# A mixture-of-experts block: expert chunks of 512, 512 and 256 tokens in place of 256, and the down product accumulated step by step

## The chip, the core and the metric

One program runs on one core of a Trainium2 chip. The core has five engines with queues of their own: TensorE (PE, with its weight loads shown apart as PEld), VectorE (DVE), ScalarE (ACT), GpSimd (POOL) and SyncE (SP, which here only issues transfers). The metric is the device time of one execution in microseconds, less is better.

## The reference, cut to what matters

`x` is 8192 tokens of 256 features. The block is a mixture of experts, an attention with a feed-forward part, and the same mixture of experts again:

```python
x = x + 0.5 * _L0_ffn_ref(_layernorm(x, axis=-1), router_w, wg, wu, wd)
x = x + _L0_attn_ref(_layernorm(x, axis=-1), ...)
x = x + 0.5 * _L0_ffn_ref(_layernorm(x, axis=-1), router_w, wg, wu, wd)
```

In `_L0_ffn_ref` each token goes to two of 8 experts, and each expert takes at most 1280 tokens (`disp`, rows that are not filled are zero):

```python
disp = disp[:, :capacity]                                   # 8 x 1280 x 256
g = jnp.einsum('ecd,edf->ecf', disp, wg)                    # 8 x 1280 x 1024
u = jnp.einsum('ecd,edf->ecf', disp, wu)
eo = jnp.einsum('ecf,efd->ecd', jax.nn.silu(g) * u, wd)     # 8 x 1280 x 256
gathered = eo[se, jnp.minimum(pos, capacity - 1)]
contrib = gathered * (sw * keep.astype(x.dtype))[:, None]
out = jnp.zeros_like(xf).at[st].add(contrib)
```

All of it is in float32. The change touches only the three products and what moves data for them.

## The kernel before

`Program.build` runs `route_first` (normalise, router), `experts(0, ...)`, `attention` and `experts(1, ...)`. Each call of `experts` (from here a turn) first chooses and inverts the routing (`choose`, `invert`), and after a barrier starts five streams of instructions, one for each engine: `pool()`, `sp()`, `pe()`, `act()`, `dve()`. The order on each engine is as it is written there, and semaphores tie them together. `experts` is what the change touches.

Precision: every operand of the three products is cut into a leading part (`dT`, `wg`, `act`) and what is left (`dT_low`, `wg_low`, `act_low`), and `product` (L580 to L584) issues three float32r matmuls for each pair of blocks: lead with lead, lead with low, low with lead. Each matmul has a weight load of its own, with 128 x 128 weights.

Tiling: each expert's 1280 slots are taken in `CH` = 5 chunks of `W` = 256 slots, 40 chunks in a turn. For a chunk:

- `gather(n)` (POOL, L686) fetches the rows of the chunk, 128 to each indirect transfer, into `d`.
- `prepare(n)` (PE, L586) transposes them into bank 6 or 7; ACT copies them out as `dT` (L635), DVE makes `dT_low` (L667).
- a chunk has `R` = 4 steps. In a step PE makes 2 of the 8 blocks of 128 hidden features, for the gate (L618, bank 0 or 1) and for `wu` (bank 2 or 3): for each of the two, 2 blocks x 2 halves of the 256 input features x 3 = 12 matmuls with 256 columns of `dT`. Gate and `wu` of a step fill one bank of 512 columns each, and the two banks of each are used in turn. PE may write the gate bank again once DVE has read it (`gate_used`), and the other once DVE has multiplied (`h_ready`).
- on the step's 512 columns follow: tanh (ACT, L657), `(tanh + 1) * gate` (DVE, L677), times `u` (DVE, L680), the leading part `act` (ACT, L660), the rest `act_low` (DVE, L683). From here on "the chain".
- `down(s, n)` (PE, L595) makes the product with `W_d` for one tile of 128 slots: 8 hidden blocks x 3 = 24 matmuls with 256 columns of `wd` and `act` as weights. `down(0, n)` stands behind the first step of chunk n + 1, `down(1, n)` behind its second step, and behind that `prepare(n + 2)`. `act` is held for two whole chunks, and the sums have banks 4 and 5, one for each chunk in turn.
- `out(n)` (ACT, L637) scales the sums into `eo`, and `add(n)` (POOL, L693) adds them to the total in HBM with indirect transfers.

Weights: SP loads 1 MB of the next expert at a time into `stage`, and `pool_cut` (POOL, L542) makes lead and low of it; three such cuts for each expert but the first, in the second to fourth chunk of the expert before, 21 in a turn, 42 in all while the experts' products run.

## Time and profile before

| | |
|---|---|
| median of 3 runs | 3478.57 us (3476.78 to 3479.32) |
| profiled execution, its own time | 3475.64 us |
| its span | 3473.8 us |
| experts' products, turn 0 | 243.8 to 948.5 us of the span |
| experts' products, turn 1 | 2764.0 to 3464.9 us |
| PE busy, whole span | 3088.7 us (89%) |
| DVE, ACT, POOL busy | 2409.5, 1410.1, 1661.0 us |

The profiled execution is 2.93 us below the median. What lies between its time and its span is 1.84 us. Times in the rows are microseconds from the span's start. A PE row's duration is the time of one matmul from start to end, and neighbours overlap: what a matmul costs in a stream is the distance from start to start. The granted TensorE clock has two levels in the rows, 1.00 (2.4 GHz) and 0.50 (1.2 GHz); a mean in between is a stretch that had both.

### The profile page before, as it was taken

The numbers are of one execution on the slowest core, as the hardware profiler recorded it, in microseconds if no ns is written. First come the engines' busy times: TensorE is split into PE (matmuls) and PEld (weight loads), VectorE is DVE, ScalarE is ACT, GpSimd is POOL, SyncE is SP. The second block draws the span as 40 slices with busy tenths as digits, with TensorE's granted clock in tenths as the row PEclk, the third lists the DMA queues.
The fourth block names the chain that finished last, engine by engine and source line by source line (L and its number), as shares of the span: only waits on it lengthen the run. The fifth ranks groups of instructions, "written<-read, shape, count | busy, mean of one in ns | idle before, by whom it ended". The sixth has DMA issues, their size and how long they took to land. (4 is left out here: it accounts for less than half of the span.)

```text
span 3473.8 us, 93417 instructions
## 1 busy us (share of the span) xinstructions
PE 3088.7 (89%) x38298; PEld 2697.6 (78%) x38300; DVE 2409.5 (69%) x5265; ACT 1410.1 (41%) x2992; POOL 1661.0 (48%) x1800
## 2 busy tenths in 40 slices
PE   8449999999956999999999999999884499999998
PEld 8339999999934777777777777777663499999998
DVE  6756666666448888888888888887646566666664
ACT  2053333333323455555554554554440533333333
POOL 2115555555266565565555555654212145555552
PEclk9999999999967999999999999999995599999999
DMA  6602222222100000000000000000001022232221
GB/s 205 179 25 65 67 68 68 67 68 56 25 22 9 18 19 19 19 19 19 18 21 18 19 19 19 16 13 13 14 17 43 25 67 67 67 68 67 68 56 24
DMA packets 122631, 154.42 MB, mean 44 GB/s; under 512 B 27873, under 2 KB 108385, under 8 KB 122081
## 3 DMA queue, kind: packets, MB, share of 16 engines
q1 hardware_dynamic: 82608, 97.03, 8.9%
q0 software_dynamic: 30720, 42.62, 7.5%
q10 hardware_dynamic: 8880, 8.79, 0.7%
q8 instruction: 308, 5.05, 0.6%
q14 instruction: 115, 0.93, 0.1%
HBM read 101.34 MB, written 55.45 MB: 45 GB/s over the span
## 5 line engine op out<-in xcount | busy, mean ns | idle before, releaser
L683 DVE TENSOR_TENSOR act_low<-th,act 128x512 fp32r<-128x512 f32 x320 | 392.7, 1227 | 223.6 <-ACT act L660 223.6
L660 ACT ACTIVATE act<-th 128x512 fp32r<-128x512 f32 x320 | 202.3, 632 | 631.8 <-DVE th L680 631.8
L583 PE MATMUL bank<-dT,wg 128*128 128x256 f32 x1280 | 368.7, 288 | 3.0 <-DVE dT_low L667 3.0
L583 PE MATMUL bank<-wd,act 128*128 128x256 f32 x1280 | 360.5, 282 | 2.1 <-DVE act_low L683 1.8
L583 PE MATMUL bank<-dT,wu_low 128*128 128x256 f32 x1280 | 361.6, 282 | 0.0
L583 PE MATMUL bank<-dT_low,wu 128*128 128x256 f32 x1280 | 361.1, 282 | 0.0
L583 PE MATMUL bank<-dT_low,wg 128*128 128x256 f32 x1280 | 361.1, 282 | 0.0
L583 PE MATMUL bank<-dT,wu 128*128 128x256 f32 x1280 | 360.7, 282 | 0.0
L583 PE MATMUL bank<-dT,wg_low 128*128 128x256 f32 x1280 | 360.6, 282 | 0.0
L583 PE MATMUL bank<-wd_low,act 128*128 128x256 f32 x1280 | 360.4, 282 | 0.0
L583 PE MATMUL bank<-wd,act_low 128*128 128x256 f32 x1280 | 359.4, 281 | 0.0
L677 DVE SCALAR_TENSOR_TENSOR th<-th,bank 128x512 f32<-128x512 f32 x320 | 218.2, 682 | 139.1 <-ACT th L657 139.1
L1000 PE MATMUL bank<-h2T,w_fc 128*128 128x128 f32 x2048 | 282.9, 287 | 3.4 <-ACT h2T L1126 0.6
L186 POOL TENSOR_SCALAR ro<-ro 128x8 f32<-128x8 f32 x64 | 13.6, 213 | 556.3 <-DVE ro L1266 556.3
L700 POOL DMA_INDIRECT tmp_x<-eo,source x80 | 127.8, 1597 | 315.8 <-ACT eo L642 303.6
L700 POOL DMA_INDIRECT out<-eo,source x80 | 127.3, 1591 | 315.7 <-ACT eo L642 303.5
L657 ACT ACTIVATE th<-bank 128x512 f32<-128x512 f32 x320 | 191.6, 599 | 193.4 <-PE bank L583 193.2
L689 POOL DMA_INDIRECT d<-tmp_xn,source x160 | 186.9, 1168 | 165.1 <-POOLq L571 96.2
L1000 PEld LDWEIGHTS bank<-h2T,w_fc 128*128 128x128 f32 x2048 | 246.8, 194 | 23.6 <-issue 12.5
L680 DVE TENSOR_TENSOR th<-th,bank 128x512 f32<-128x512 f32 x320 | 220.0, 688 | 45.8 <-PE bank L583 42.9
L583 PEld LDWEIGHTS bank<-dT,wg 128*128 128x128 f32 x1280 | 242.3, 189 | 3.8 <-DVE dT_low L667 3.8
L583 PEld LDWEIGHTS bank<-wd,act 128*128 128x128 f32 x1280 | 241.0, 188 | 2.9 <-DVE act_low L683 2.9
(269 smaller groups left out, 8730.2 us busy)
## 6 DMA issues: line engine op xcount, KB each, us to landing
stage<-in_wg SPq DMA_DIRECT2D x16, 1024.0 KB, 4.9
stage<-in_wu SPq DMA_DIRECT2D x16, 1024.0 KB, 5.0
stage<-in_wd SPq DMA_DIRECT2D x16, 1024.0 KB, 5.4
x<-in_x SPq DMA_DIRECT2D x16, 512.0 KB, 5.4
tmp_xn<-xn ACTq DMA_DIRECT2D x16, 512.0 KB, 6.0
x<-tmp_x SPq DMA_DIRECT2D x64, 128.0 KB, 2.1
out<-x SPq DMA_DIRECT2D x64, 128.0 KB, 1.7
tmp_xn<-xn SPq DMA_DIRECT2D x64, 128.0 KB, 1.9
```

The costliest lines, as they stand in the source:

```text
L186: self.own_pool.done(g.tensor_scalar(out, in_, scale, eps, ALU.mult, ALU.add))
L583: m = nc.tensor.matmul(out, left[x].bitcast(F32R), right[y].bitcast(F32R), start=first and n == 0, stop=last and n == 2)
L657: nc.scalar.activation(th[q][:, :], self.bank[:, q, :], ACT.Tanh, scale=0.5).then_inc(tanh, 1)
L660: nc.scalar.activation(act_[par][0][:, 2 * r:2 * r + 2, :].rearrange("p f w -> p (f w)").bitcast(F32R), th[q][:, :], ACT.Copy).then_inc(ac ...
L677: v.scalar_tensor_tensor(th[q][:, :], th[q][:, :], 1.0, self.bank[:, q, :], ALU.add, ALU.mult).then_inc(gate_used, 1)
L680: v.tensor_tensor(th[q][:, :], th[q][:, :], self.bank[:, 2 + q, :], ALU.mult).then_inc(h_ready, 1)
L683: v.tensor_tensor(rest.bitcast(F32R), th[q][:, :], lead, ALU.subtract).then_inc(act_ready, 1)
L689: nc.gpsimd.indirect_dma_start(out=d[n % 2][:, s, :], out_offset=None, in_=self.dram["xn"][:, :], in_offset=bass.IndirectOffsetOnAxis(ap=s ...
L700: nc.gpsimd.indirect_dma_start(out=self.dram[total][:, :], out_offset=bass.IndirectOffsetOnAxis(ap=self.source[:, n * S + s:n * S + s + 1] ...
L1000: m = pe_.matmul(bank[:, no, f * P:(f + 1) * P], self.w_fc[:, k, fb * P:(fb + 1) * P], h2T[:, k, :], start=k == 0, stop=k == KD - 1)
```

## The change

- An expert's 1280 slots are taken in three chunks of 512, 512 and 256 (256, 512, 512 for the first expert), 24 chunks in a turn. `S` is the number of 128-slot tiles in a chunk.
- A step still fills one gate bank and one `wu` bank of 512 columns. In a chunk of 512 it is one hidden block (`count` = 1) with 512 columns in each matmul, 6 matmuls for each of the two, and the chunk has 8 steps. In a chunk of 256 the step is what it was.
- The product with `W_d` is made for each step: `down` takes the step's `act` block and adds its part to the sums of all tiles of the chunk, which lie in banks 4 and 5 together. Each step has 12 of its matmuls, with 256 columns, as before on average. It stands two steps behind the step that made `act` (three for the first step of a chunk, whose part comes together with that of the second).
- `act` and `act_low` are rings of four buffers of one step each, in place of two whole chunks. ACT waits for `down` of four steps before.
- The transposes of a chunk go to banks 6 and 7 together, in the middle of the chunk before, 8 for a chunk of 512.
- The sums of one chunk only fit the banks: the first `down` of a chunk waits until `out` of the chunk before is done (`eo_ready`).
- POOL cuts one of the next expert's three weights in each of the three chunks; the cut of `wg` and `wu` waits for the last `wu` product only, that of `wd` for the last `down`.
- Each turn begins with a chunk of 256. `attention`, `choose`, `invert` and `route_first` stay as they are.

The diff, cut to its core (`S` tiles of a chunk, `t` the step's number in the turn, `r` in its chunk):

```diff
-        nc, v, W = self.nc, self.nc.vector, 256
-        CH, S = CAP // W, W // P
-        CHUNKS = E * CH
-        R = FB // 2
+        nc, v = self.nc, self.nc.vector
+        chunks = [(e, S) for e in range(E) for S in ((2, 4, 4) if e == 0 else (4, 4, 2))]
+        CHUNKS, PER, STEPS, RING = len(chunks), 3, E * CAP * FB // (P * 4), 4
+        tile0 = [sum(S for _, S in chunks[:n]) for n in range(CHUNKS + 1)]
+        step0 = [FB // 4 * t for t in tile0]
...
-                    nc.gpsimd.wait_ge(u_mm, R * (n0 + (e - 1) * CH))
-                    nc.gpsimd.wait_ge(down_mm, n0 + (e - 1) * CH)
+                    nc.gpsimd.wait_ge(down_mm if parts[k][0] == "wd" else u_mm, t0 + step0[(e - 1) * PER])
...
-            d = [sb(f"d{u}", [P, S, WIDE]) for u in range(2)]
-            dT = [pair(f"dT{u}", [P, KD, W]) for u in range(2)]
-            act_ = [pair(f"act{u}", [P, FB, W]) for u in range(2)]
+            d = [sb(f"d{u}", [P, 4, WIDE]) for u in range(2)]
+            dT = [pair(f"dT{u}", [P, KD, 512]) for u in range(2)]
+            act_ = [pair(f"act{u}", [P, 512]) for u in range(RING)]
...
+            def middle(n, r):
+                return n + 1 < CHUNKS and r == (step0[n + 1] - step0[n]) // 2
...
-                    nc.tensor.wait_ge(rows_here[par], 16 * S * ((n0 + n) // 2 + 1))
-                    need(nc.tensor, dT_ready, n0 + n - 1)
+                    par, S = n % 2, chunks[n][1]
+                    nc.tensor.wait_ge(rows_here[par], upto(n))
+                    need(nc.tensor, dT_ready, n0 + n)
                     for s in range(S):
                         for k in range(KD):
-                            t = nc.tensor.transpose(self.bank[:, 6 + par, k * W + s * P:k * W + (s + 1) * P], d[par][:, s, k * P:(k + 1) * P], self.c("ident"))
+                            t = nc.tensor.transpose(self.bank[:, 6 + k, s * P:(s + 1) * P], d[par][:, s, k * P:(k + 1) * P], self.c("ident"))
+                def up(n, e, S, r, t):
+                    par, q, W, count = n % 2, t % 2, S * P, 4 // S
+                    for bank, wt, k_wt, free, signal in ((q, wg, 0, gate_used, g_mm), (2 + q, wu, 1, h_ready, u_mm)):
+                        nc.tensor.wait_ge(weights_ready, wt0 + 3 * e + k_wt + 1)
+                        need(nc.tensor, free, t0 + t - 1)
+                        for f in range(count):
+                            for k in range(KD):
+                                fb = count * r + f
+                                m = product(self.bank[:, bank, f * W:(f + 1) * W], [w[:, k, fb * P:(fb + 1) * P] for w in wt[e % 2]], [x[:, k, 0:W] for x in dT[par]],
+                                            k == 0, k == KD - 1)
+                        m.then_inc(signal, 1)
+
+                def down(n, e, S, r, t):
+
+                    W, count = S * P, 4 // S
+                    if r == 0:
+                        need(nc.tensor, eo_ready, n0 + n)
                         nc.tensor.wait_ge(weights_ready, wt0 + 3 * e + 3)
-                    for f in range(FB):
-                        if s == 0 and f % 2 == 0:
-                            nc.tensor.wait_ge(act_ready, R * (n0 + n) + f // 2 + 1)
-                        m = product(self.bank[:, 4 + par, s * D:(s + 1) * D], [t[:, f, s * P:(s + 1) * P] for t in act_[par]], [t[:, f, :] for t in wd[e % 2]],
-                                    f == 0, f == FB - 1)
-                    if s == S - 1:
-                        m.then_inc(down_mm, 1)
+                    nc.tensor.wait_ge(act_ready, t0 + t + 1)
+                    for f in range(count):
+                        fb = count * r + f
+                        for s in range(S):
+                            at = f * W + s * P
+                            m = product(self.bank[:, 4 + s // 2, s % 2 * D:(s % 2 + 1) * D], [x[:, at:at + P] for x in act_[t % RING]], [w[:, fb, :] for w in wd[e % 2]],
+                                        fb == 0 and s % 2 == 0, fb == FB - 1 and s % 2 == 1)
...
+                late = []
+                for n, e, S, r, t in steps():
+                    if r == 0:
+                        nc.tensor.wait_ge(dT_ready, n0 + n + 1)
+                    up(n, e, S, r, t)
+                    if middle(n, r):
+                        prepare(n + 1)
+                    late.append((n, e, S, r, t))
+                    while late and late[0][4] + (3 if late[0][3] == 0 else 2) <= t:
+                        down(*late.pop(0))
...
+                    if n > 0 and r == 2:
+                        out(n - 1)
+                    if middle(n, r - 1):
+                        leading(n + 1)
...
+                    need(nc.scalar, down_mm, seen - RING)
...
-                    if e + 1 < E and 1 <= step <= 3:
-                        pool_cut(e + 1, step - 1)
+                    if e + 1 < E:
+                        pool_cut(e + 1, step)
```

How PE's instructions stand, turn 0, at the last product with `wu` before a `down`. Before, chunk 1 (the names are written, moving operand, weights):

```order
L583 MATMUL bank<-dT_78,wu_32 128x256
L583 MATMUL bank<-dT_low,wu_32 128x256
L583 MATMUL bank<-dT_78,wu_low 128x256
L583 MATMUL bank<-wd_36,act_80 128x256
L583 MATMUL bank<-wd_low,act_80 128x256
L583 MATMUL bank<-wd_36,act_low 128x256
```

And now, chunk 1, a chunk of 512:

```order
L591 MATMUL bank<-dT_78,wu_32 128x512
L591 MATMUL bank<-dT_low,wu_32 128x512
L591 MATMUL bank<-dT_78,wu_low 128x512
L591 MATMUL bank<-wd_36,act_84 128x256
L591 MATMUL bank<-wd_low,act_84 128x256
L591 MATMUL bank<-wd_36,act_low 128x256
```

The matmuls of the gate and of `wu` are twice as wide and half as many; those of `down` are as they were, and 12 of them stand behind nearly every step, where 24 stood behind two of four.

How ACT's instructions stand around the sums of a chunk (`eo`) and the copy of the next transposes (`dT`). Before, chunk 1:

```order
L642 ACTIVATE eo0_86<-bank,share 128x256 x2
L634 ACTIVATE share<-d0_74 128x2
L635 ACTIVATE dT0_76<-bank 128x512
L657 ACTIVATE th0_84<-bank 128x512
L660 ACTIVATE act1_82<-th0_84 128x512
```

And now, chunk 2:

```order
L658 ACTIVATE eo1_91<-bank,share 128x256 x4
L670 ACTIVATE th0_88<-bank 128x512
L673 ACTIVATE act2_84<-th0_88 128x512
L670 ACTIVATE th1_89<-bank 128x512
L673 ACTIVATE act3_86<-th1_89 128x512
L670 ACTIVATE th0_88<-bank 128x512
L673 ACTIVATE act0_80<-th0_88 128x512
L649 ACTIVATE share<-d1_75 128x4
L650 ACTIVATE dT1_78<-bank 128x1024
```

The sums are four copies in a row ahead of the tanh of the third step, and the copy of `dT`, twice as wide, has moved three steps behind them.

How POOL's instructions stand at the start of a turn. Before:

```order
L689 DMA d0_74<-tmp_xn,source 128x264 x2
L689 DMA d1_75<-tmp_xn,source 128x264 x2
L689 DMA d0_74<-tmp_xn,source 128x264 x2
L689 DMA d1_75<-tmp_xn,source 128x264 x2
L548 CAST wg1_30<-stage_40 128x2048
L550 TENSOR_TENSOR wg1_low_31<-stage_40,wg1_30 128x2048
```

And now:

```order
L701 DMA d0_74<-tmp_xn,source 128x264 x2
L701 DMA d1_75<-tmp_xn,source 128x264 x4
L701 DMA d0_74<-tmp_xn,source 128x264 x4
L549 CAST wg1_30<-stage_40 128x2048
L551 TENSOR_TENSOR wg1_low_31<-stage_40,wg1_30 128x2048
```

The first cut stands one chunk earlier: it waits for the third gather only, which waits for the first chunk's `dT`.

## Rows read from the trace of the kernel before

**Rows 1.** Page: busy time of each engine; PE and its clock in 40 slices.

```profile
PE 3088.7 (89%) x38298; PEld 2697.6 (78%) x38300; DVE 2409.5 (69%) x5265; ACT 1410.1 (41%) x2992; POOL 1661.0 (48%) x1800
...
PE   8449999999956999999999999999884499999998
...
PEclk9999999999967999999999999999995599999999
```

**Rows 2.** Windows of the two turns: us, busy us (instructions) per engine, clock, DMA.

```profile
243.80:948.50 704.70, 703.52 (x5916) 702.91 (x5916) 434.25 (x519) 252.13 (x477) 357.25 (x196) 1.00 0.27 60
2764.00:3464.90 700.90, 699.73 (x5903) 699.12 (x5902) 434.14 (x519) 251.92 (x477) 355.52 (x194) 1.00 0.27 60
```

**Rows 3.** Line L583, the products' matmuls: what ended PE's idle time (us, times).

```profile
its engine sat idle before it (us, times) until:
  DVE dT_low L667: 6.8, 4
  DVE act_low L683: 4.7, 6
```

**Rows 4.** Timeline of PE: start us, us, instruction; 66 matmuls from first to last.

```profile
604.12 0.28 PE L583 MATMUL bank<-dT_low,wg 128*128 128x256 f32 x1
...
611.95 0.28 PE L583 MATMUL bank<-dT_low,wu 128*128 128x256 f32 x1
```

**Rows 5.** Timeline of PE at the lower clock; 22 matmuls from first to last.

```profile
244.14 0.41 PE L583 MATMUL bank<-dT_low,wg 128*128 128x256 f32 x1
...
248.83 0.41 PE L583 MATMUL bank<-dT,wu_low 128*128 128x256 f32 x1
```

**Rows 6.** Timeline of PE in attention: runs of plain float32 matmuls, clock 1.00.

```profile
1322.08 2.05 PE L1000 MATMUL bank<-h2T,w_fc 128*128 128x128 f32 x16
...
1499.79 2.75 PE L1011 MATMUL bank<-w_p,aT 128*128 128x256 f32 x12
...
1502.60 1.88 PE L902 MATMUL bank<-w_qk,hT 128*128 128x512 f32 x4
```

**Rows 7.** Lines L1000, L1011, L902: duration ns of one matmul, least/median/most.

```profile
L1000 PE MATMUL bank<-h2T,w_fc x2048: 275/275/579, 1130.9 to 2612.2; 128*128 128x128 f32 x187
...
L1011 PE MATMUL bank<-w_p,aT x1024: 379/379/795, 1140.6 to 2615.5; 128*128 128x256 f32 x171
...
L902 PE MATMUL bank<-w_qk,hT x256: 592/592/1062, 981.1 to 2411.6; 128*128 128x512 f32 x128
```

**Rows 8.** Timeline of DVE, turn 0, at the end of a cut of weights and behind it.

```profile
475.70 2.99 DVE L683 TENSOR_TENSOR act_low<-th,act 128x512 fp32r<-128x512 f32 x1 [0.70 <-ACT act L660]
478.61 0.67 DVE L677 SCALAR_TENSOR_TENSOR th<-th,bank 128x512 f32<-128x512 f32 x1
479.31 0.69 DVE L680 TENSOR_TENSOR th<-th,bank 128x512 f32<-128x512 f32 x1
480.70 0.69 DVE L683 TENSOR_TENSOR act_low<-th,act 128x512 fp32r<-128x512 f32 x1 [0.70 <-ACT act L660]
...
486.48 0.68 DVE L677 SCALAR_TENSOR_TENSOR th<-th,bank 128x512 f32<-128x512 f32 x1
487.34 0.69 DVE L680 TENSOR_TENSOR th<-th,bank 128x512 f32<-128x512 f32 x1 [0.17 <-PE bank L583]
488.73 0.69 DVE L683 TENSOR_TENSOR act_low<-th,act 128x512 fp32r<-128x512 f32 x1 [0.70 <-ACT act L660]
489.33 0.68 DVE L677 SCALAR_TENSOR_TENSOR th<-th,bank 128x512 f32<-128x512 f32 x1
```

**Rows 9.** Timeline of POOL, the same stretch.

```profile
471.21 1.91 POOL L548 CAST wd<-stage 128x2048 fp32r<-128x2048 f32 x1
473.21 4.93 POOL L550 TENSOR_TENSOR wd_low<-stage,wd 128x2048 fp32r<-128x2048 f32 x1
```

**Rows 10.** Line L683: duration ns of one, least/median/most; page: its mean.

```profile
L683 DVE TENSOR_TENSOR act_low<-th,act x320: 691/693/3003, 250.7 to 3460.2; 128x512 fp32r<-128x512 f32 x160
...
L683 DVE TENSOR_TENSOR act_low<-th,act 128x512 fp32r<-128x512 f32 x320 | 392.7, 1227 | 223.6 <-ACT act L660 223.6
```

**Rows 11.** Timeline of ACT: the sums of one chunk, and the leading part of `dT`.

```profile
481.13 0.84 ACT L642 ACTIVATE eo<-bank,share 128x256 f32<-128x256 f32 x2 [0.46 <-PE bank L583]
481.86 0.20 ACT L634 ACTIVATE share<-d 128x2 f32<-128x2 f32 x1
481.95 0.60 ACT L635 ACTIVATE dT<-bank 128x512 fp32r<-128x512 f32 x1
```

**Rows 12.** Timeline of PE, the last `down`: the gap between its halves.

```profile
3460.55 0.28 PE L583 MATMUL bank<-wd,act_low 128*128 128x256 f32 x1
3460.95 0.38 PE L583 MATMUL bank<-wd,act 128*128 128x256 f32 x1
```

More of the change, by code:

```diff
@@ L514, in experts @@
     def experts(self, turn, total, rows, cols):
-        nc, v, W = self.nc, self.nc.vector, 256
-        CH, S = CAP // W, W // P
-        CHUNKS = E * CH
-        R = FB // 2
+        nc, v = self.nc, self.nc.vector
[3 more added lines that the diff above has]
+        step0 = [FB // 4 * t for t in tile0]
+        tiles_of = [sum(S for _, S in chunks[q::2]) for q in range(2)]
         with ExitStack() as tmp:
@@ L533, in experts @@
             eo_kept = [self.sem(f"ex_eo_kept{q}") for q in range(2)]
-            wt0, n0 = turn * 3 * E, turn * CHUNKS
-            HALF = CHUNKS // 2
+            wt0, n0, t0 = turn * 3 * E, turn * CHUNKS, turn * STEPS
+            upto = lambda n: 16 * (turn * tiles_of[n % 2] + sum(S for _, S in chunks[n % 2:n + 1:2]))
             def sp_load(e, k):
@@ new lines, in pe @@
+                prepare(0)
+                late = []
[8 more added lines that the diff above has]
+                        down(*late.pop(0))
+                for step in late:
+                    down(*step)
@@ L643, in out @@
+                    need(nc.scalar, eo_kept[par], upto(n) - 16 * chunks[n][1])
+                    for s in range(chunks[n][1]):
+                        at = tile0[n] + s
+                        o = nc.scalar.activation(eo_sb[par][:, s, :], self.bank[:, 4 + s // 2, s % 2 * D:(s % 2 + 1) * D], ACT.Copy, scale=self.share[:, at:at + 1])
                     o.then_inc(eo_ready, 1)
                 leading(0)
[L646 to L660 removed]
@@ new lines, in act @@
+                for n, e, S, r, t in steps():
+                    if n > 0 and r == 2:
+                        out(n - 1)
+                    if middle(n, r - 1):
+                        leading(n + 1)
+                    q, seen = t % 2, t0 + t + 1
+                    nc.scalar.wait_ge(g_mm, seen)
+                    need(nc.scalar, act_ready, seen - 2)
+                    nc.scalar.activation(th[q][:, :], self.bank[:, q, :], ACT.Tanh, scale=0.5).then_inc(tanh, 1)
+                    nc.scalar.wait_ge(h_ready, seen)
+                    need(nc.scalar, down_mm, seen - RING)
+                    nc.scalar.activation(act_[t % RING][0][:, :].bitcast(F32R), th[q][:, :], ACT.Copy).then_inc(act_lead, 1)
```

108 lines of the change are left out of this document (35 added, 73 removed).

## The prediction

> **What bounds the kernel now.** First I read the page. PE is busy 89% of the span, and two stretches of its 40 slices, one in each turn of the experts, stand at 9 with the clock at its upper level [rows 1]. The windows of these two stretches say it exactly: in 704.70 and 700.90 us PE is busy for 703.52 and 699.73 us, while DVE has 434, ACT 252 and POOL 357 [rows 2]. The third view says whether PE is kept waiting inside them: before the products' matmuls it waited 6.8 us for `dT_low` and 4.7 us for `act_low` in both turns together, PE and its weight loads added up, and for nothing else [rows 3]. So both turns are bound by the rate at which PE issues these matmuls. Everything else there (DVE, ACT, POOL, the gathers) is cover, and attention in the middle is not touched. The question is what one matmul costs, and the change is worth what it takes from that.
>
> **What a matmul costs.** A row's duration (0.28 us) is not it, since neighbours overlap. From the first row of a stream to the one 66 matmuls on, 604.12 to 611.95, it is 7.83 / 66 = 0.1186 us for 256 columns [rows 4]. At the lower clock the same matmul took (248.83 - 244.14) / 22 = 0.2132 us [rows 5], which is 256 columns at 1.2 GHz and nothing more. At 2.4 GHz the columns alone would then take 0.1066 us; the stream pays 0.0120 us above it. Attention's plain float32 matmuls, also with 128 x 128 weights each, show what that excess is. For a run I take its length less one duration [rows 6, 7], over the count less one: 128 columns (2050 - 275) / 15 = 118 ns, 256 columns (2750 - 379) / 11 = 215.5 ns, 512 columns (1880 - 592) / 3 = 429 ns. The last two are proportional to the columns, at twice the time of a column in the experts' kind, and the first is not: it would be 107 and is 118, the very number of the experts' matmul, whose columns also take 107. So what I read is a floor of some 118.5 ns for a pair of weight load and matmul, which vanishes under any matmul whose columns take 213 ns.
>
> **The change, part by part.**
>
> *Wider matmuls.* A turn has 7680 / 2 = 3840 matmuls for gate and `wu`: 40 chunks x 4 steps x 24. Four of an expert's five parts of 256 slots now go in chunks of 512. So in both turns 6144 matmuls of 256 columns become 3072 of 512. Removed: 6144 x 0.1186 = 728.7 us. Added: 3072 x the cost of a float32r matmul with 512 columns, which no row shows. Its columns take 0.2132 us by the lower-clock row, which has the same length in time. Bounds from the nearest rows: 0.2132 (nothing on top) gives 655.0 us; 0.1186 x 2 = 0.2372 (all of it proportional) gives 728.7. I take 0.2155, the row of attention that has the same stream time under the same clock and one weight load [rows 6]: 662.0 us. Gain 728.7 - 662.0 = 66.7 us, between 73.7 and 0. All of it is on the path, since PE has no idle time to fall into.
>
> *Down.* 3840 matmuls of 256 columns in both turns, the same form and number: 0. Writing four interleaved sums in place of one costs nothing that a row shows. The gap at the last `down`, 0.40 instead of 0.12 us [rows 12], goes, because `down` of two older steps now stands between the last `wu` product and the last `act_low`: -0.3 in each turn, -0.6 us.
>
> *Transposes.* As many as before (320); PE changes between the two kinds 32 times less, at some hundredths of a microsecond: -1, taken as 0 to -2.
>
> *The first chunk of a turn.* POOL's first cut moves forward by a chunk. While POOL works on weights, DVE's `act_low` is held: 2.99 us in place of 0.69 [rows 8], and it ends 0.6 us behind POOL's subtraction, which ran to 478.14 [rows 9]. At the start PE has only three `up` steps of 2.85 us ahead of it, and the gate of the fourth waits for the second step's `L677` behind such a held `act_low`. Some 1 us a turn (between 0 and 2.5): +2 us.
>
> *New waits.* The first `down` of a chunk waits for `out`. Behind it on PE stands everything. From the end of the chunk's last `down` PE has two steps of 512 to do, 2 x 12 x 0.2155 = 5.2 us. ACT needs four copies, 2 x 0.84 = 1.7 us [rows 11], perhaps one `act` ahead of them, 0.6 us. Slack 2.9 us: 0, and if this cover were gone, each of 48 chunks would pay what is missing. The tanh behind `out` starts 0.4 us late; PE needs its bank a step and a half later: 0. The copy of `dT` is twice as wide, ACT 1.2 us from 0.60 [rows 11] and DVE 1.4 (512 columns take it 0.69 [rows 8]), in the middle of a chunk, with four steps to go before PE needs them (two in a chunk of 256): 0. ACT's wait for `down` of four steps back is over two steps early: 0. POOL has the same gathers, adds and cuts in a turn 34 us shorter, busy 357 of 670: 0.
>
> *DVE's step.* This is the cover that shrinks. PE's step of 512 will take 12 x 0.2155 + 12 x 0.1186 = 4.01 us, where it took 36 x 0.1186 = 4.27. A DVE step takes 2.85 us, 486.48 to 489.33 [rows 8]. A cut holds DVE up: its mean `act_low` is 1227 ns against a median of 693 [rows 10], (1227 - 693) x 320 / 42 = 4.1 us for each cut. In two steps DVE wins back at least one surplus of 1.16 us, so it is at most 2.9 us late. After the end of a `wu` product PE has `down` (1.42) and a step (2.59) to do before it wants the bank whose L677 follows, 4.0 us. 2.9 is under 4.0: 0.
>
> *Sum.* -66.7 - 0.6 - 1 + 2 = -66 us. Against the profiled execution, 3475.64 us, that is 3409; that one ran 2.9 us under the median, so with the runs' median 3478.57 the same sum gives 3412. I forecast 3411.
>
> **The rivals.**
>
> *A cost on top of each matmul (3441 us).* The 0.0120 us could be added to every float32r matmul, whatever its width. Then 512 columns take 0.2132 + 0.0120 = 0.2252, 691.8 us, gain 36.9. Against it: at the lower clock nothing was added [rows 5], and attention's 256 columns pay 2.3 ns.
>
> *Columns at a fixed rate (3471 us).* Float32r's moving operand could be read at 116.3 ns for 256 columns plus the 2.3 ns of attention's rows. 512 columns then take 0.2349, 721.6 us, gain 7.1 us, and nearly nothing comes of the change. Against it: 118 ns for attention's 128 columns, which are read at half that rate. For it: no row here shows float32r at the upper clock in another width. The Trainium skill (TensorE: Matmul & The Clock Gate, section Back-to-back issue gap) says the same in other numbers: N / 2.4 + 2.5 ns, 109 ns for 256 columns and 216 for 512, so that doubling the width saves 2.5 ns in each pair, 8 us here. The trace differs from it at 256 columns, 118.6 ns, and agrees at attention's 256.
>
> *DVE behind the cuts (3533 us, slower).* The place is `up` of the fourth step of a chunk of 512, where no `down` stands behind the step ahead. If the lag of 2.9 us found no slack there, each of 42 cuts would stall PE for it, 122 us, less the gain: +55. It decides from 66.7 / 42 = 1.6 us for each cut. Against it: the lag is the same now, and PE shows no wait for DVE's bank releases in either turn [rows 3]. For it: PE's step is shorter now, and behind the third step of a chunk stands no `down` at all.
>
> *Part of that, or of the wait for `out`*, at 10 to 35 us: 3420 to 3445.
>
> That the change doesn't do what it says can be left out: the order on PE shows the wide matmuls.
>
> **How the numbers follow.** The forecast 0.76, a part lost to waits 0.07, a cost on top 0.06, a fixed rate 0.06 (half of it within the band), slower by DVE 0.05. The forecast's own bounds, a matmul between 0.2132 and 0.2175 us, small terms and a clock in attention that falls otherwise by 3 us, give 3400 to 3422. With the case of some waits the range is 3399 to 3436. Faster 0.92, same 0.03, slower 0.05; 0.2% (7 us) is about what a measurement of this kernel can tell from no change.
>
> **What the new profile would show.** The `wu` and gate matmuls of 512 columns in a stream 0.2155 us apart (0.2252 or 0.2349 for the rivals), a step of 4.01 us, each turn's stretch some 33 us shorter, PE's waits before its products still under 10 us in total, and the gap at the last `down` gone. Wrong would be: PE waiting for L688 or L691 of the new file (the gate's and `wu`'s banks) behind each cut, or for `eo` at the first `down` of a chunk; or attention more than 5 us longer or shorter than its 1815 us between the turns.

## The result and the profile after

Before takes 3477.68 us, the changed kernel 3455.70, the medians of four runs each (3476.07 to 3479.32 and 3454.47 to 3461.11); ratio 0.9938, with an interval from 0.9922 to 0.9953. Faster, as forecast, but by 22 us in place of 66, and outside the range. Of the profiled execution, 3456.08 us long, the two turns' windows are these (us, then busy us and instructions of PE, of its weight loads, DVE, ACT and POOL, granted clock, DMA share, GB/s):

```profile
243.50:935.50 692.00, 692.00 (x4380) 628.80 (x4380) 422.83 (x503) 241.86 (x444) 340.46 (x194) 1.00 0.28 61
2752.40:3444.40 692.00, 692.00 (x4380) 628.78 (x4380) 422.87 (x503) 241.73 (x444) 340.60 (x194) 1.00 0.28 61
```

They answer to [rows 2]. PE is busy for all of the window, more fully than before, and has 1536 matmuls less in it. From its first product matmul to its last a turn takes 691.94 and 691.90 us, before 704.31 and 703.68: 24.2 us won in both together, where 66 were forecast. Attention between them takes 1816.96 us, before 1812.74, which gives 4.2 back. This part isn't touched by the change, and in the kernels below it takes 1812.6 to 1821.7 without any order in it; so I compare turns where a few microseconds matter.

Is PE kept waiting? The products' line is now L591 (before: [rows 3]). First what ended PE's idle time, then who waited for these matmuls (us, times):

```profile
its engine sat idle before it (us, times) until:
  DVE dT_low L680: 6.8, 4
who waited for it (us, times):
  ACT th L670: 287.3, 189
...
  DVE th L691: 8.2, 35
```

It is the same 6.8 us at the turns' starts, and the 4.7 us for `act_low` have gone. PE never waits for DVE's releases of the banks, nor for `eo` at the first `down` of a chunk. The gap inside the last `down` [rows 12] has gone too: its last matmuls start 0.12 us apart throughout. So the time isn't in waits, and the spacing of the matmuls is left. The timeline of PE in a chunk of 512, to be read against [rows 4]: two steps of `wu` and gate, then the `down` of two steps, then gate again (start us, duration, instruction):

```profile
304.86 0.39 PE L591 MATMUL bank<-dT,wu 128*128 128x512 f32 x1
...
308.72 0.39 PE L591 MATMUL bank<-dT,wu_low 128*128 128x512 f32 x1
308.94 0.28 PE L591 MATMUL bank<-wd,act 128*128 128x256 f32 x1
...
311.70 0.28 PE L591 MATMUL bank<-wd,act_low 128*128 128x256 f32 x1
311.81 0.40 PE L591 MATMUL bank<-dT,wg 128*128 128x512 f32 x1
...
313.20 0.39 PE L591 MATMUL bank<-dT,wu 128*128 128x512 f32 x1
```

Three numbers come out of it. (a) 512 columns: (308.72 - 304.86) / 17 = 0.2271; away from the first six behind a `down` the single starts stand 226.7 ns apart, forecast 215.5. (b) The first six behind a `down` take 313.20 - 311.81 = 1.39 us, where six others take 1.36: 28 ns more, at 224 places. With it the mean of the 3072 is 228.7 ns. (c) 256 columns: (311.70 - 308.94) / 23 = 0.1200, nearly every one of them (the first of a `down` behind 512 columns comes after 113 to 114, at 192 places), where before they were 118.7 in the mean, changing between 113 and 123. Number (c) was forecast as no change at all, since nothing about these matmuls changes in the code.

Summed over both turns, start to start: gate and `wu` 922.4 us before and 892.2 after (-30.2; the 3072 wide ones alone 702.6, forecast 662.0), `down` 458.0 and 461.4 (+3.4), everything else +2.6.

### The profile page after: what moved, and what is told of

It is laid out like the page before. It is cut to its first block and busy times, and to the rows that moved or that the text cites. A ratio compares the mean times of both kernels' runs of the same rounds, so it can differ in the third digit from the quotient of the medians.

```text
span 3453.8 us, 87088 instructions
## 1 busy us (share of the span) xinstructions
PE 3071.0 (89%) x35228; PEld 2553.2 (74%) x35228; DVE 2386.9 (69%) x5233; ACT 1389.5 (40%) x2928; POOL 1631.9 (47%) x1800
## 5 line engine op out<-in xcount | busy, mean ns | idle before, releaser
L694 DVE TENSOR_TENSOR act_low<-th,act 128x512 fp32r<-128x512 f32 x320 | 368.1, 1150 | 223.3 <-ACT act L673 223.3
L591 PE MATMUL bank<-wd,act 128*128 128x256 f32 x1280 | 363.9, 284 | 0.0
L591 PE MATMUL bank<-wd,act_low 128*128 128x256 f32 x1280 | 362.3, 283 | 0.0
L591 PE MATMUL bank<-wd_low,act 128*128 128x256 f32 x1280 | 362.2, 283 | 0.0
L591 PE MATMUL bank<-dT,wg 128*128 128x512 f32 (+1 forms) x768 | 277.2, 361 | 3.0 <-DVE dT_low L680 3.0
L186 POOL TENSOR_SCALAR ro<-ro 128x8 f32<-128x8 f32 x64 | 13.6, 213 | 554.4 <-DVE ro L1279 554.4
L591 PE MATMUL bank<-dT_low,wg 128*128 128x512 f32 (+1 forms) x768 | 275.5, 359 | 0.0
L591 PE MATMUL bank<-dT,wg_low 128*128 128x512 f32 (+1 forms) x768 | 272.8, 355 | 0.0
L591 PE MATMUL bank<-dT,wu 128*128 128x512 f32 (+1 forms) x768 | 272.5, 355 | 0.0
L591 PE MATMUL bank<-dT_low,wu 128*128 128x512 f32 (+1 forms) x768 | 272.5, 355 | 0.0
L591 PE MATMUL bank<-dT,wu_low 128*128 128x512 f32 (+1 forms) x768 | 272.5, 355 | 0.0
L591 PEld LDWEIGHTS bank<-wd_low,act 128*128 128x128 f32 x1280 | 244.9, 191 | 7.5
L591 PEld LDWEIGHTS bank<-wd,act 128*128 128x128 f32 x1280 | 244.8, 191 | 7.5
L1024 PE MATMUL bank<-w_p,aT 128*128 128x256 f32 x1024 | 247.1, 396 | 1.8 <-issue 1.8
L591 PEld LDWEIGHTS bank<-wd,act_low 128*128 128x128 f32 x1280 | 244.7, 191 | 0.0
```

Of the source, the lines that this page charges most:

```text
L186: self.own_pool.done(g.tensor_scalar(out, in_, scale, eps, ALU.mult, ALU.add))
L591: m = nc.tensor.matmul(out, left[x].bitcast(F32R), right[y].bitcast(F32R), start=first and n == 0, stop=last and n == 2)
L694: v.tensor_tensor(rest[:, :].bitcast(F32R), th[q][:, :], lead[:, :], ALU.subtract).then_inc(act_ready, 1)
L1024: m = pe_.matmul(bank[:, 2, 0:D], aT[:, f, :], self.w_p[:, f, :], start=f == 0, stop=f == FB - 1)
```

## The experiments

My theory with both traces: float32r has a cost on top of its columns at every width (the first rival), and on top of that two smaller things, the step (b) and the slower 256 columns (c), belong either to the new order of the matmuls or to something that the diff doesn't show. The rival theories: the excess belongs to the order (two `down` products between wide ones, four sums interleaved), or to traffic of the other engines.

**Bare matmuls of every width.** Behind the first turn, with all engines held at a barrier, a block of matmuls is added that writes banks nobody reads:

```
+            if turn == 0:
+                self.probe(wg[1][0], wu[1][0])
+                nc.all_engine_barrier()
...
+        for k in range(K):
+            pe.matmul(out(k, 256), left(k, P), right[:, 0:256], **go)
+        for k in range(K):
+            pe.matmul(out(k, 384), left(k, P), right[:, 0:384], **go)
```

and so on for each width and type, K being 24 and `left` stepping through eight parts of a weight tile.

> The changed kernel with a block of extra matmuls on PE behind the first turn, between two barriers, all other engines still, nothing of it used: 24 in a row of each form, weights 128 x 128 in turn from 8 places, after 80 to warm up; then 4 times 12 of 256 and 12 of 512 columns. Read from start to start. Theory A, a constant on top of each float32r matmul (1/2.4 ns a column + 13.3 ns, which the new trace shows in 120.0 ns at 256 and 226.7 at 512): 128 columns 67 ns, 256 120, 384 173, 512 227, also with nothing else running. Theory B, the prediction's floor for a pair of weight load and matmul: 118 ns at 64, 128 and 256 columns alike, 384 162, 512 215; the 227 of the new trace would then come from the other engines. Theory C, a fixed rate of reading: 60 ns at 128, 120 at 256, 180 at 384, 235 at 512. With weights of 64 columns (half a weight load) the constant of theory A halves if it is the weight load's, and stays 13 ns if it is the matmul's. Plain float32: 111, 216 and 429 ns at 128, 256 and 512 by the traces so far. If the step from 256 to 512 costs 28 ns by itself, the alternating part shows it without any other engine.

The timeline of PE in this block (x24 is a series of 24; a plain float32 matmul appears as two instructions, x48; then bf16; the last two rows are from an alternation of 12 and 12, float32r):

```profile
955.96 2.76 PE L753 MATMUL bank<-wu,wg 128*128 128x64 f32 x24
958.55 2.88 PE L755 MATMUL bank<-wu,wg 128*128 128x128 f32 x24
961.27 3.09 PE L757 MATMUL bank<-wu,wg 128*128 128x256 f32 x24
964.20 4.33 PE L759 MATMUL bank<-wu,wg 128*128 128x384 f32 x24
968.36 5.64 PE L761 MATMUL bank<-wu,wg 128*128 128x512 f32 x24
...
987.39 5.58 PE L770 MATMUL bank<-wu,wg 128*128 128x128 f32 x48
992.80 10.53 PE L772 MATMUL bank<-wu,wg 128*128 128x256 f32 x48
1003.16 17.33 PE L774 MATMUL bank<-wu,wg 128*128 128x512 f32 x40
...
1023.76 1.50 PE L777 MATMUL bank<-wu,wg 128*128 128x128 bf16 x24
1025.10 2.78 PE L779 MATMUL bank<-wu,wg 128*128 128x256 bf16 x24
1027.72 5.34 PE L781 MATMUL bank<-wu,wg 128*128 128x512 bf16 x24
...
1038.52 2.91 PE L786 MATMUL bank<-wu,wg 128*128 128x512 f32 x12
1041.26 1.60 PE L784 MATMUL bank<-wu,wg 128*128 128x256 f32 x12
```

The start of a series to that of the next, over its count, is the spacing, but for the change from one width to the next: 384 columns (968.36 - 964.20) / 24 = 0.1733. The medians of the single starts inside a series leave that change out:

| columns | 64 | 128 | 256 | 384 | 512 |
|---|---|---|---|---|---|
| float32r, ns | 112 | 111 | 120.0 | 173 | 227 |
| plain float32, ns each instruction | 112 | 112 | 216 | | 429 |
| bf16, ns | | 56 | 109 | | 216 |

From 256 to 512 columns float32r takes 53.4 ns for each 128, which is one column in 1 / 2.4 ns, and 13.3 ns on top of that at 256, 384 and 512, with the moving operand at the place that it has here (the last experiments move it). Plain float32 and bf16 pay 2.3 to 2.5 on top. Float32 pairs of weight load and matmul came no closer than some 112 ns in a series, at 64 and at 128 columns: that is the floor, and the experts' 256 columns at 120 lie above it. The alternation of 12 and 12 shows the step with nothing else running, 1038.52 to 1041.26 is 2.74 us where 12 at 226.7 ns make 2.72, and its first six starts are 233, 236, 228, 233, 230, 227 ns apart as in the kernel. Part of this comes back in the other direction, since the first start behind the change to 256 columns comes after 113 ns: the whole round of 24 takes 4.18 us, 20 ns more than 12 x 120.0 and 12 x 226.7. So traffic and order are out as causes of the 226.7. The Trainium skill (TensorE: Matmul & The Clock Gate, section Back-to-back issue gap) has N / 2.4 + 2.5 ns for the upper clock: it holds here for bf16, 109 and 216, and not for float32r.

**Is 120 instead of 118.7 a matter of the kernel around it?** The same block behind the first turn of the kernel before:

> The kernel before with the same block of extra matmuls behind its first turn, the same form, order and addresses. In the kernel before, the experts' 256-column matmuls lie 118.7 ns apart in a pattern of six (113 to 123), in the changed kernel and in the extra block 120.0 flat. If the 118.7 is a matter of the whole program or the chip's state, the extra block shows it here too; if it is a matter of what the products read and write, it is 120.0 here as well, between products at 118.7.

The block gives the same durations and single spacings as in the changed kernel, 120.0 ns at 256 columns and 227 at 512, on another chip. Three of its series, to be read against 961.27, 964.20 and 968.36 above:

```profile
973.07 3.09 PE L744 MATMUL bank<-wu,wg 128*128 128x256 f32 x24
976.00 4.33 PE L746 MATMUL bank<-wu,wg 128*128 128x384 f32 x24
980.16 5.64 PE L748 MATMUL bank<-wu,wg 128*128 128x512 f32 x24
```

Just ahead of it, in the same execution, the experts' 256 columns run at their 118.7. So it is neither the chip nor the execution, but something in the operands or the order.

**The changed kernel once more**, on the chip of the next two:

> The changed kernel itself, beside the others on one chip: 3456 us, ratio 0.994. Attention took 1817.0 us in its trace where it took 1812.7 before the change, with no instruction of it changed. If this is where the chip's clock windows fall, a second profile gives another number, within some 5 us; if it is a cost of the change, it gives 1817 again.

3456.49 us, ratio 0.9929 (0.9912 to 0.9945). Turns of 692.69 and 691.74 us, the spacings the same. Attention takes 1821.7 us in this trace, 4.7 more than in the first one of the same kernel, so the 4.2 us by which attention was longer in that one are not shown to be a cost of the change.

**The new order without the new width.** Chunks of 256 only, everything else as changed (the ring, the sums over the chunk, `down` two steps behind):

```
-        chunks = [(e, S) for e in range(E) for S in ((2, 4, 4) if e == 0 else (4, 4, 2))]
-        CHUNKS, PER, STEPS, RING = len(chunks), 3, E * CAP * FB // (P * 4), 4
+        chunks = [(e, S) for e in range(E) for S in (2, 2, 2, 2, 2)]
+        CHUNKS, PER, STEPS, RING = len(chunks), 5, E * CAP * FB // (P * 4), 4
...
-                    if e + 1 < E:
+                    if e + 1 < E and step < 3:
```

> The changed kernel with chunks of 256 only, 5 for each expert: order, step-wise down, ring of four, one set of sums, transposes in the middle of a chunk as in the changed kernel, but no matmul wider than 256. It splits the change into its width and all the rest. If the loss against the prediction lay in the rest (a cost of order, ring or banks), it is slower than the kernel before by what is missing from the changed one, some 40 us: 3518 us. If the width's worth is just small (3072 x (2 x 120.0 - 226.7) = 41 us at the new trace's spacings), the rest costs what lies between 41 and the measured 22: 11520 matmuls at 120.0 instead of 118.8 ns are 14 us, so about 3492 to 3497 us. If the 120.0 belongs to the wide chunks, this kernel shows 118.7 again and 3478 us.

3491.97 us, ratio 1.0038 (1.0025 to 1.0051): slower than before, with the same 11520 matmuls of the products. Turns 709.54 and 709.69 us. Timeline of PE, five products of 12 matmuls up to a transpose (columns as above):

```profile
600.67 0.28 PE L591 MATMUL bank<-dT,wg 128*128 128x256 f32 x1
...
607.87 0.60 PE L600 MATMUL bank<-const,d 128*128 128x128 f32 x4
```

7.20 / 60 = 0.1200. So (c) doesn't need the wide matmuls. Against this kernel the width brings 709.6 - 691.9 = 17.7 us a turn, 35.4 in both, and 3491.97 - 3456.49 = 35.5 in the medians of the same chip.

**Fewer steps from 256 to 512 columns.** `down` of two steps follows every second step:

```
-                    while late and late[0][4] + (3 if late[0][3] == 0 else 2) <= t:
+                    while r % 2 and late and late[0][4] + 2 <= t:
```

> The changed kernel with the down of two steps together behind every second step, so that PE goes from down to a wide gate product 128 times in place of 224. In the new trace the six wide matmuls behind a down take 1388 ns and 1360 behind wu. If that step costs 28 ns by itself, PE saves 96 x 28 = 2.7 us; if it comes from what the other engines do at that time, nothing is saved. By time alone the two can hardly be told apart (0.1%); the spacings in the trace tell.

3455.04 us, ratio 0.9928 (0.9911 to 0.9945), turns of 691.30 and 691.42. The timeline of PE, a `down` of 24, then two steps:

```profile
317.60 0.28 PE L591 MATMUL bank<-wd,act 128*128 128x256 f32 x1
...
320.47 0.40 PE L591 MATMUL bank<-dT,wg 128*128 128x512 f32 x1
...
321.86 0.39 PE L591 MATMUL bank<-dT,wu 128*128 128x512 f32 x1
...
323.22 0.39 PE L591 MATMUL bank<-dT,wg 128*128 128x512 f32 x1
...
324.58 0.39 PE L591 MATMUL bank<-dT,wu 128*128 128x512 f32 x1
```

The six behind the `down` take 1.39 us, the next three groups 1.36: the 28 ns belong to the step from 256 to 512 columns. That is by the place, and the time saved is less than was expected. Of the 224 steps behind a `down` 128 are left, 96 x 28 ns = 2.7 us, but 32 rows of transposes now have a wide product behind them, whose starts show a step of about the same size, and 64 times fewer a `down` gives its 7 ns back. That leaves 64 x 28 - 64 x 7 ns = 1.3 us; the turns are 1.1 us shorter together and the medians don't tell the two kernels apart.

**The old places of the tiles, under the new order.** The change makes tiles larger, and so moves those behind them. The narrow kernel again, with the sizes and places of before (cut to the main lines):

```
-            d = [sb(f"d{u}", [P, 4, WIDE]) for u in range(2)]
-            dT = [pair(f"dT{u}", [P, KD, 512]) for u in range(2)]
-            act_ = [pair(f"act{u}", [P, 512]) for u in range(RING)]
+            d = [sb(f"d{u}", [P, 2, WIDE]) for u in range(2)]
+            dT = [pair(f"dT{u}", [P, KD, 256]) for u in range(2)]
+            act_ = [pair(f"act{u}", [P, FB, 256]) for u in range(2)]
...
-            eo_sb = [sb(f"eo{u}", [P, 4, D]) for u in range(2)]
+            eo_sb = [sb(f"eo{u}", [P, 2, D]) for u in range(2)]
```

> The chunks of 256 in the changed kernel's order (step-wise down, ring), with every tile in SBUF of the size, place and stride of the kernel before. The kernel with the changed memory took 3492 us, 13.6 more than before, with 120.0 ns for every matmul. If the place and stride of the operands cost it, the spacings are 118.7 again and the time 3478 us; if it is the order, they stay at 120.0 and 3492.

3476.38 us, ratio 0.9993 (0.9983 to 1.0002). Timeline of PE, gate, `wu`, then a transpose:

```profile
602.50 0.28 PE L592 MATMUL bank<-dT,wg 128*128 128x256 f32 x1
...
603.92 0.28 PE L592 MATMUL bank<-dT,wu 128*128 128x256 f32 x1
...
605.34 0.60 PE L601 MATMUL bank<-const,d 128*128 128x128 f32 x4
```

2.84 / 24 = 0.1183, the changing pattern of before is back, and the turns are 703.59 and 702.59 us. The same instructions in the same order cost 1.3 ns less each, 11520 x 1.3 = 15 us, where the two ratios to before, 1.0038 and 0.9993, stand 0.0045 x 3478 = 15.7 us apart. The sizes and places of the tiles do it, not the order.

**Which tile?** The kernel before with room for 512 columns in `dT`, of which it uses 256:

```
-            dT = [pair(f"dT{u}", [P, KD, W]) for u in range(2)]
+            dT = [pair(f"dT{u}", [P, KD, 512]) for u in range(2)]
```

> The kernel before with one thing of the changed memory: dT has room for 512 columns, of which 256 are used, so that the stride between its two halves doubles and all behind it moves; order as before. If the operands' place costs the 1.3 ns, the products show 120.0 and the time is 3492 us; if not, 118.7 and 3478.

3478.47 us, ratio 0.9994 (0.9985 to 1.0004), the pattern of before. So it isn't the length of `dT`'s rows. The first tile that grew is `d`: a buffer of it had 2 x 264 x 4 = 2112 bytes in each partition, two of them 4224 = 16 x 256 + 128; now 4224 each and 8448 = 33 x 256 together. All tiles behind have multiples of 256 bytes, so `dT` and `act` stood 128 bytes off a multiple of 256 from the weights, and now stand 0 off.

**Those 128 bytes alone.** An unused tile ahead of `d`, in the changed kernel and in the narrow one:

```
+            sb("pad", [P, 32])
             d = [sb(f"d{u}", [P, 4, WIDE]) for u in range(2)]
```

> The changed kernel with an unused tile of 128 bytes a partition ahead of d, so that dT and act, and all that is allocated behind them, move by 128 bytes against the weights; nothing else. Where every tile lay as before the change, the 256-column matmuls took 118.7 ns, else 120.0. In that layout dT and act start 128 bytes off a multiple of 256 from the weights' tiles, in the changed kernel on a multiple. Theory D, that this offset decides: 256 columns 118.7 ns again, 5376 of them, 7 us; for 512 columns unknown, between 226.7 (nothing) and 215.5 (all of the excess gone, 34 us). So 3449 us or less beside 3456. If the sizes or strides matter and not the offset: 3456.

> The chunks of 256 in the changed order and in the changed memory, with the same 128 bytes ahead of d. Without them 3492 us and 120.0 ns flat, with all tiles as before the change 3476 and 118.7. Theory D: 118.7 and 3476 to 3478 us. If it is another thing of the layout (act in steps of 512, dT's stride): 3492.

The narrow kernel goes from 3491.97 to 3474.58 us (ratio to before 0.9993, 0.9984 to 1.0002). The changed kernel gets slower, where 3449 or less was expected: 3460.00 (0.9949, 0.9936 to 0.9963), turns of 695.46 and 694.67. Its 256 columns return to 118.7, and six of its 512 columns take 1.40 us where they took 1.36, 232.8 ns each (1.385 behind a `down`, as in the changed kernel). The timeline of PE in it, the last six of a `wu` product up to the `down`:

```profile
327.28 0.40 PE L592 MATMUL bank<-dT,wu 128*128 128x512 f32 x1
...
328.68 0.28 PE L592 MATMUL bank<-wd,act 128*128 128x256 f32 x1
```

So at the old place the width is worth 3474.58 - 3460.00 = 14.6 us, at the new one 35.5.

One thing of these two runs matters for the cause. In `down` the moving operand is `wd`, which lies ahead of the added bytes and stays where it was; only its weights operand, `act`, moves. Its spacing changes like that of the gate and `wu`, where the moving operand `dT` moves and the weights stay. So it is not the place of the moving operand alone.

**The place by itself.** The bare block again, at 256 and at 512 columns, with the moving operand's start moved in its tile; the weights stay where they were:

```
+        for k in range(K):
+            pe.matmul(out(k, 256), left(k, P), right[:, 16:272], **go)
```

> The changed kernel with a block of extra float32r matmuls on PE behind the first turn, nothing of it used, all other engines still: 24 in a row with 256 columns, and 24 with 512, for a moving operand that starts 0, 4, 16, 32, 64, 128, 192, 256, 384, 512 and 640 bytes from an address that lies a multiple of 8 KB from the weights' tile; the weights go through 8 places 512 bytes apart. Theory D: 120 ns (and 227) at 0, 256 and 512, less at 128, 384 and 640, whatever it is at the small ones. If only the tile's place counts, all are alike.

The timeline of PE; L753, 761, 763, 765 and 767 are 256 columns at 0, 64, 128, 192 and 256 bytes, L775, 783 and 785 are 512 columns at 0, 64 and 128:

```profile
956.78 3.04 PE L753 MATMUL bank<-wu,wg 128*128 128x256 f32 x24
...
968.21 2.89 PE L761 MATMUL bank<-wu,wg 128*128 128x256 f32 x24
970.93 3.01 PE L763 MATMUL bank<-wu,wg 128*128 128x256 f32 x24
973.78 2.89 PE L765 MATMUL bank<-wu,wg 128*128 128x256 f32 x24
976.51 3.02 PE L767 MATMUL bank<-wu,wg 128*128 128x256 f32 x24
...
987.95 5.65 PE L775 MATMUL bank<-wu,wg 128*128 128x512 f32 x24
...
1010.26 5.66 PE L783 MATMUL bank<-wu,wg 128*128 128x512 f32 x24
1015.75 5.73 PE L785 MATMUL bank<-wu,wg 128*128 128x512 f32 x24
```

Start to start over 24 the second series of these takes (970.93 - 968.21) / 24 = 0.1133, the third 0.1188. All of them, from the single starts of the second half of each series:

| bytes off | 0 | 4 | 16 | 32 | 64 | 128 | 192 | 256 | 384 | 512 | 640 |
|---|---|---|---|---|---|---|---|---|---|---|---|
| 256 columns, ns | 120.0 | 123.3 | 116.7 | 116.7 | 113.3 | 118.2 | 113.3 | 120.0 | 119.1 | 120.0 | 119.0 |
| 512 columns, ns | 226.7 | 236.7 | 231.7 | 233.3 | 228.8 | 232.9 | 233.3 | 226.7 | 233.3 | 226.7 | 233.3 |

The places 0, 256 and 512 are alike, and 128, 384 and 640 nearly so; and 0 and 128 give the kernels' numbers: 120.0 and 226.7 as changed, 118.2 and 232.9 where the products with the 128 bytes have 118.7 and 232.8. So the change made its `down` slower, and its wide matmuls got the best place for theirs, both without a line that says so. The table also shows that the 13.3 ns are not one constant of float32r: over the columns' own time, 106.7 and 213.3 ns, the two widths pay 13.3 and 13.3 at 0 bytes, but 6.7 and 15.5 at 64, and 11.5 and 19.6 at 128.

**Does a better place pay?** The kernel before, 64 bytes on (so at 192):

```
+            sb("pad", [P, 16])
             d = [sb(f"d{u}", [P, S, WIDE]) for u in range(2)]
```

> The kernel before with an unused tile of 64 bytes ahead of d, nothing else. The extra blocks showed a 256-column float32r matmul at 120.0 ns where the two operands start a multiple of 256 bytes apart, 118.6 at 128 bytes, 113.3 at 64 or 192. In the kernel before it is 128; here 192. Theory D (the place of the operands): 113.3 ns instead of 118.7 for 11520 matmuls, 62 us less: 3416 us, less than the changed kernel. If it holds only in a bare block and not beside the other engines: 3478 us.

3453.99 us, ratio 0.9933 (0.9919 to 0.9946): an unused tile of 64 bytes brings what the whole change brings, though not the 3416 us of the bare block's spacing. Timeline of PE: a `down` of 24 up to a gate, and one chunk on `wu`, the next `down` and the gate behind it:

```profile
605.75 0.28 PE L584 MATMUL bank<-wd,act 128*128 128x256 f32 x1
...
608.57 0.28 PE L584 MATMUL bank<-dT,wg 128*128 128x256 f32 x1
...
616.04 0.28 PE L584 MATMUL bank<-dT,wu 128*128 128x256 f32 x1
...
622.84 0.28 PE L584 MATMUL bank<-wd,act 128*128 128x256 f32 x1
...
625.56 0.28 PE L584 MATMUL bank<-dT,wg 128*128 128x256 f32 x1
```

The first `down` takes 2.82 / 24 = 0.1175. But from 616.04 to 622.84 it is 6.80 / 60 = 0.1133, and the `down` behind that takes 2.72 / 24 = 0.1133 too: here the products run at the bare block's spacing, with the other engines at work. The trace has these two levels and little between them. A stretch nearly always keeps its level until PE changes to another product or to transposes, and a third of all starts (3763 of 11518) are 114 ns or less; with that the mean inside the stretches is some 116.3. What sets the level at such a change was not tried.

And the changed kernel with each width at a good place: 512 columns at 0, `act` and the 256 columns of `dT` 64 bytes on:

```
+            sb("pad", [P, 16])
             act_ = [pair(f"act{u}", [P, 512]) for u in range(RING)]
+            cols_of = lambda S: slice(0, 512) if S == 4 else slice(16, 272)
```

(`cols_of(S)` then stands for `0:W` where `dT` is written and read.)

> The changed kernel with each operand where its width wants it: dT in chunks of 512 stays a multiple of 256 bytes from the weights (226.7 ns, the least found for 512 columns), dT in chunks of 256 starts 64 bytes on, and act is moved by 64 bytes. Theory D: 3840 matmuls of down and 1536 of gate and wu at 113.4 instead of 120.0, 35 us less than 3457: 3421 us. With before_64 at 3416 this would mean that the wide chunks bring nothing once the operands are placed. If placing costs the step to the 512-column matmuls more than 28 ns, up to 3430.

3439.16 us, ratio 0.9892 (0.9877 to 0.9907), faster than both kernels. Its first turn and a `down` of 12 in it:

```profile
243.30:928.80 685.50, 685.49 (x4380) 622.31 (x4380) 409.05 (x503) 242.82 (x444) 342.89 (x195) 1.00 0.28 61
```

```profile
609.86 0.28 PE L593 MATMUL bank<-wd,act 128*128 128x256 f32 x1
...
611.27 0.40 PE L593 MATMUL bank<-dT,wg 128*128 128x512 f32 x1
...
612.65 0.39 PE L593 MATMUL bank<-dT,wu 128*128 128x512 f32 x1
```

1.41 / 12 = 0.1175 for this `down`; the trace has the two levels again, 1012 of its 5374 narrow starts at 114 ns or less. The wide ones kept 226.7 (six behind a `down` 1.38 to 1.39). Start to start, the narrow matmuls take 637.3 us in place of 650.9, which is 13.6 of the 13.8 that the turns became shorter. Expected were 3421 us, by the bare block's 113.3 for all of them.

## Why the prediction was wrong

**What bounds the kernel: right.** PE is idle for 1.2 us of each turn's window before and for none of it after, and the turns of every kernel here moved with the number of matmuls times their spacing.

**What a matmul costs: this step failed.** It said "a floor of some 118.5 ns for a pair of weight load and matmul, which vanishes under any matmul whose columns take 213 ns", and rested on (2050 - 275) / 15 = 118 ns for attention's 128 columns, "the very number of the experts' matmul". In the trace of before the single starts of that very run [rows 6] are 214 ns apart once and 111 or 112 the other fourteen times; one pause inside a row of sixteen made 112 into 118. The floor is 112, the experts' 118.7 isn't it, and the agreement was chance. What stood against the first rival (128 columns pay, 256 and 512 of attention don't) was plain float32, which pays 2.3 ns where float32r pays 13.3 at every width.

**The term mis-sized by it:** 3072 x 0.2155 = 662.0 us. It measured 3072 x 0.2287 = 702.6, so 40.6 us are missing by it. That is nearly all of the 44 between forecast and medians; between the two profiled executions 46 are missing, and the rest of them is 3.4 of `down`, 2.2 of everything else and 4.2 of attention, less 4.1 that the narrow matmuls of gate and `wu` gave more than forecast. 34.4 of these are 226.7 for 215.5, and 6.3 the step behind each `down`, which no row of before could show. The rival that adds a cost to each matmul, with a chance of 0.06, came nearest. It took the 12.0 ns of before for the excess, which is 13.3 at the new place; 3072 x (228.7 - 225.2) = 10.8 us with the step, and 3.4 for `down`, bring its 3441 to 3455. But part of that is luck as well: the same excess at both widths holds at the new place only. At the old one, where its 12.0 ns were read, 512 columns take 232.8 and pay 19.5. The bounds of my own term, 0.2132 and 0.2372, held the value; the range didn't, since I cut it to what one value of them gave.

**`Down` at nothing: wrong by some 5 us.** 3840 x 1.3 ns = 5.0 by the place. To this come 2.6 since 32 of the `down` now stand behind a row of transposes, where the first spacing is 202 ns in place of 119; off it go 3.2 of waits that have gone and 1.2 at the first matmul behind 512 columns. Together that is 3.2, and +3.4 was measured. The form and number are the same, as the step says, but not the place of `act`. It was the same for the 1536 narrow matmuls of gate and `wu`.

**The rest held.** Transposes, the first chunk and the last gap were to give +0.4 and everything else than the products' matmuls gave +2.6. Even this is mostly a matter of which sum a start is counted in: the product behind a row of transposes begins 28 ns after the last of them, where others are 109 apart, and its own first spacing is longer by about as much. With 32 rows less, 2.6 us move from the products to the transposes. The waits costed at nothing cost nothing, `out` and the wider `dT` among them: PE idles for `dT_low` 6.8 us as before. DVE's step: a step of 512 with its `down` takes 4.18 us, 316.88 to 321.06 between two starts of gate (forecast 4.01), and leaves DVE more slack, not less; the rival of 3533 us found nothing to stall, not behind one cut. Its mean `act_low` fell from 1227 [rows 10] to 1150 ns. The row is of the page (busy us, mean ns of one, idle before and its releaser):

```profile
L694 DVE TENSOR_TENSOR act_low<-th,act 128x512 fp32r<-128x512 f32 x320 | 368.1, 1150 | 223.3 <-ACT act L673 223.3
```

The rival of part waits is out for the same reason. The rival of a fixed rate, 0.2349, is out at the new place (226.7); at the old one, 128 bytes off, 232.8 comes near to it, and the width is worth 14.6 us there. Attention was longer by 4.2 us, inside the 5 that I allowed.

**A part that I hadn't seen: the place of the tiles.** Taken by ratios to before, the new order and ring alone are worth -2.4 us (0.9993, its interval reaching over 1), the 128 bytes +15.7 (to 1.0038), the width at the new place -34.8 (to 0.9938). In another order of the same three: the width at the old place ends at 0.9949, -17.7 with the order, and the bytes then give some -4. So the tile sizes took nothing from this change on the whole; they decided what its width is worth. Nothing in [rows 4] or the diff's text could tell it, but the sizes in the diff could have made me ask.

## What to carry to other kernels

Before a forecast rests on the spacing of matmuls, take it from single starts of one series, never from the length of a merged row over its count, and only within one data type: plain float32 says nothing of float32r. When a change alters the size of a tile, work out where every tile behind it comes to lie; in this kernel, bound by matmuls, 64 bytes were worth as much as the change itself, and unused bytes ahead of a tile are a cheap experiment.

## What the runs showed of the hardware

- With both operands a multiple of 256 bytes apart, float32r with a weight load for each matmul takes its columns at 2.4 GHz and 13.3 ns (256, 384, 512 columns: 120.0, 173, 226.7); bf16 and plain float32 pay 2.3 to 2.5 ns there. At the lower clock [rows 5] the excess isn't seen, 213.2 ns for 256.
- Float32 matmuls with few columns (64 or 128, float32r or plain) came no closer than 111 to 112 ns in a series; bf16 with 128 columns takes 56. A float32r matmul with weights of 64 columns takes 113 and 230 at 256 and 512.
- The spacing of float32r matmuls depends on where the operands start: 113.3 to 123.3 ns at 256 columns, 226.7 to 236.7 at 512, and the best place of one width isn't that of the other. The places 0, 256 and 512 bytes are alike, and 128, 384 and 640 nearly so. In the bare block only the moving operand was moved, in the kernels' `down` only the weights operand, and both change the spacing; this fits the distance between the two as what counts, modulo 256 bytes, but both together were never moved by the same amount.
- With the operand at 0 bytes, going from 256 to 512 columns costs 28 ns over the next six matmuls, in a bare block too, and the way back gives some 7 of them again; at 128 bytes, where every six take 1.40 us, it doesn't.
- At the places where the bare block takes 113.3 ns, the products' 256 columns run at two levels, some 117.7 and 113.3, and change between them nearly always where PE changes from one kind of product to another or to transposes (0.1175 and 0.1133 for two `down` of the kernel before with 64 bytes more). So neither the three operand pairs of each sum nor the other engines' work by itself keeps them from 113.3, since both are there at either level. What sets the level is open.
